# Four stages of a two-layer transformer kernel rebuilt: top-64 search, attention blend, banded attention, experts

## The chip, the cores and the metric

The kernel runs on one core of one Trainium2 chip. The metric is device time in microseconds (us) of one launch. The core has a matrix engine (TensorE, PE in the profile, with its weight loads as PEld), a vector engine (VectorE, DVE), a scalar engine (ScalarE, ACT), GpSimd (POOL) and the engine that issues DMAs (SyncE, SP). TensorE accumulates into PSUM, eight banks of 128 x 512 floats.

## The reference, cut to what matters

The input is one sequence of 2048 tokens of width 128. Each of the two layers has attention and a feed-forward part.

```python
# layer 0 attention: 16 query heads, 4 key heads of width 64, causal band of 64
scores = einsum('bqhd,bkhd->bhqk', q, k) / sqrt(64)
scores = where((i >= j) & (i - j < 64), scores, -inf)
y = einsum('bhqk,bkhd->bqhd', softmax(scores), v) ; x + y @ wo.T
# layer 0 feed-forward: top 2 of 16 experts (hidden 176, capacity 320) plus one shared expert
h = silu(x @ w_gate) * (x @ w_up) @ w_down
# layer 1 attention: 16 heads of width 8, no mask, 2048 x 2048 scores a head
dense  = softmax(attn) @ v
keep   = the 64 largest scores of each row           # lax.top_k(attn, 64)
sparse = softmax(where(keep, attn, -1e9)) @ v
out    = sigmoid(a) * dense + (1 - sigmoid(a)) * sparse
# layer 1 feed-forward: 8 experts in 2 groups
```

## The kernel before

The program is a chain of blocks, one function each; all engines meet at the end of a block. Inside a block each engine has an instruction list of its own, written out by hand, and engines wait for each other's semaphores, so the order on each engine is the order of the text. Tokens are handled in 16 tiles of 128 rows (`NT`) or 4 blocks of 512 (`NB`).

**Projection** (`window_project`). It makes q, k and v of layer 0. At its end, for each of 16 tiles, TensorE makes v once for the tile (L262) and once more for its upper 64 tokens (L263), and ScalarE copies both (L294, L295).

**Banded attention** (`window_attend`). A tile of 128 queries sees 192 keys (`SPAN`), 64 old and 128 current. The work of a tile is 8 units (`UN`) of two heads. A unit is, on TensorE: a bf16 matmul that puts the mask into PSUM (L393), two score matmuls of 64 rows x 128 queries against 192 keys (L398), four transposes of the probabilities (L409, L410), and four matmuls with v (L419 for the old keys, L420 for the current ones). VectorE takes the row maximum (L525), its negative times a scale (L530) and copies the turned probabilities (L496); ScalarE does the exponentials (L573) and copies the old part (L554). Once a tile the result is normalised (L507), turned (L434) and multiplied by `wo` (L442). TensorE issues the scores two units ahead.

**Experts** (`experts0`). The loop runs over 17 experts (the shared one first) and, inside, over 4 blocks of 512 tokens: 68 units. Three matmuls give gate and up (L717 to L719, float32, 512 columns), ScalarE applies silu, VectorE multiplies (L778, L779), eight small matmuls go down into token-major PSUM (L727, L728; one pair for each 128 tokens), and VectorE adds each 128 x 128 piece to x, times the token's routing weight (L787). Weights of an expert are loaded one expert ahead.

**Search** (`find_thresholds`). For each of 256 tiles (16 heads x 16 tiles of 128 rows) it looks for a value between the 64th and the 65th largest of 2048 scores a row. Scores are matmuls of bf16 parts (L1074, four of 512 columns for a row of 2048). A tile passes four steps, one head apart, and each step makes the scores again in PSUM: in steps 0 to 2 ScalarE counts the scores above a trial value with a Sign that sums its output (L1106, in halves of 1024), and in step 3 it pushes away the scores on the wrong side of the best trial value (L1112, Relu), VectorE combines (L1171) and takes the 8 nearest (L1141, MAX8). Step 0 also takes the row maximum (L1160). GpSimd turns counts into new trial values, 8 tiles at a time (L1208, L1211, L1214). Tiles that have a row whose 64th score isn't among those 8 are done again in full, one by one, by `rank_far_rows`: scores, then eight rounds of MAX8 (L1435) and MATCH_REPLACE8 (L1436).

**Blend** (`blend_heads`). For each head and each block of 512 queries, a group, it runs over 16 key chunks of 128. For a chunk, TensorE makes the scores less the row maximum (L1565) and the scores less the threshold (L1568), both bf16 with 512 columns; ScalarE takes exp (L1642) and VectorE keeps the exp where the second is not negative (L1702). Two float32 matmuls with the 32 padded columns of v add both to one PSUM bank, at partitions 0 and 32 for even chunks and 64 and 96 for odd ones (L1573, L1575). TensorE's text is, chunk by chunk, the two scores and then the v matmuls of the chunk three earlier (`LAG = 3`). Once a group ScalarE copies the bank (L1634) and TensorE adds up its parts (L1584).

Of the kernel before, what the change touches and what calls it, by code (L numbers as in the profile page):

```python
# [15 lines left out]
F32 = mybir.dt.float32  # L16
# [5 lines left out]
ds = bass.ds  # L22
# [24 lines left out]
Z0 = 1.8627  # L47
HAZ = 0.889
WINDOW = 7
KBIG = 1e20  # L50
# [22 lines left out]
def constants(nc, c, sem):  # L73

    ones_ready, picked = sem("const_ones"), sem("const_picked")
    with nc.Block() as block:
# [16 lines left out]
        def _(pool):  # L93
# [26 lines left out]

            for n in range(2):
                m = c["maskf"][:, n]
                pick(m, [[0, 2], [-1, SPAN]], WIN0, 1, ALU.is_ge, NEG)
                pick(m, [[0, 2], [1, SPAN]], -1, -1, ALU.is_ge, NEG)

            pick(c["maskf"][:, 0], [[0, 2], [1, SPAN]], -WIN0, 0, ALU.is_ge, NEG)
# [67 lines left out]
def window_project(nc, c, sem, ap, w, hn_t, ps):  # L194
# [6 lines left out]
    with ExitStack() as ctx:  # L201
# [20 lines left out]
        def _(pe):  # L222
# [35 lines left out]
            for i in range(NT):  # L258
                if i >= 2:
                    pe.wait_ge(v_moved, i - 1)  # L260
                o = ps[:, 6 + i % 2]
                pe.matmul(o[:, 0:256], hn_t[:, i * P:(i + 1) * P], wkv[:, 256:512], start=True, stop=True)  # L262
                pe.matmul(o[0:WIN0, 256:512], hn_t[:, i * P + WIN0:(i + 1) * P], wkv[:, 256:512],  # L263
                          start=True, stop=True).then_inc(v_ready, 1)

        @block.scalar
        def _(act):
# [24 lines left out]
            for i in range(NT):  # L292
                act.wait_ge(v_ready, i + 1)
                act.copy(w["v"][:, i], ps[:, 6 + i % 2, 0:256])  # L294
                act.copy(w["v_old"][:, i + 1], ps[0:WIN0, 6 + i % 2, 256:512]).then_inc(v_moved, 1)  # L295

        @block.vector
        def _(dve):
            dve.memset(w["v_old"][:, 0], 0.0)
# [31 lines left out]
def window_attend(nc, c, sem, ap, w, x, ps):  # L331

    UN = 8
    loaded, staged = sem("w_loaded"), sem("w_staged")
    s_ready, m_ready, nb_ready, p_ready = sem("w_scores"), sem("w_max"), sem("w_nbias"), sem("w_probs")
    t_ready, tc_taken, to_taken = sem("w_turned"), sem("w_curtaken"), sem("w_oldtaken")
    pv_done, rd_ready, y_ready = sem("w_weighed"), sem("w_rden"), sem("w_y")
    yt_ready, yt_taken, out_ready, out_taken = sem("w_ytr"), sem("w_ytt"), sem("w_out"), sem("w_outtaken")
    with ExitStack() as ctx:
# [5 lines left out]
        k_t = [sb(f"w_k{b}", [P, 2, SPAN]) for b in range(2)]  # L345
        v_cur = [sb(f"w_vc{b}", [P, 256]) for b in range(2)]
        v_old = [sb(f"w_vo{b}", [WIN0, 256]) for b in range(2)]
        probs = [sb(f"w_p{b}", [P, 2, SPAN]) for b in range(2)]
        pt_cur = [sb(f"w_ptc{b}", [P, 2, P]) for b in range(2)]
        pt_old = [sb(f"w_pto{b}", [WIN0, 2, P]) for b in range(2)]  # L350
        top = [sb(f"w_top{b}", [P, 2]) for b in range(2)]
        nbias = [sb(f"w_nb{b}", [P, 2]) for b in range(2)]
# [3 lines left out]
        ps_s, ps_t, ps_y, ps_z, ps_o = ps[:, 0:3], ps[:, 3:5], ps[:, 5:7], ps[:, 7], ps[:, 7]  # L356
        S_BANK = [u % 3 for u in range(UN)]
# [1805 lines left out]
```

## Time and profile before

| | us |
|---|---|
| median of 3 runs | 5863.15 (5830.35 to 5863.86) |
| span of the profiled execution | 5871.9 |

| busy over the span | PE | PEld | DVE | ACT | POOL |
|---|---|---|---|---|---|
| us | 4676.3 | 1784.6 | 3306.0 | 3284.6 | 1237.3 |
| share | 80% | 30% | 56% | 56% | 21% |

The profiled execution's own time is its span; what lies around it isn't in the profile. An engine's busy time is the union of its instructions; waits and DMA issues are not counted. The granted clock of TensorE stands as a share of its upper level (1.00 is 2.4 GHz, 0.50 is 1.2 GHz).

### The profile page before, as it was taken

Reading aid. Unit: us, or ns where it says so; the run is one execution under the profiler, and the core shown is the slowest. Engines: PE = TensorE matmul, PEld = TensorE weight load, DVE = VectorE, ACT = ScalarE, POOL = GpSimd, SP = SyncE. Lnnn points to the kernel's source line nnn. Section 1 sums busy time; section 2 is a strip of 40 time slices with the busy share of each in tenths; the row PEclk is TensorE's granted clock in tenths of the full one; section 3 lists DMA queues with packets and bytes.
Section 4 is the critical chain, followed back from the end, with each engine's and each line's share of the span. In section 5 each row is a group of like instructions: output and inputs, shape, how many; then the busy total and the mean of one; then the engine's idle time right before and its main releaser. Section 6 shows DMA issues by size and latency. Waiting matters only on the chain. (4 is left out here: it accounts for less than half of the span.)

```text
span 5871.9 us, 70889 instructions
## 1 busy us (share of the span) xinstructions
PE 4676.3 (80%) x16194; PEld 1784.6 (30%) x16194; DVE 3306.0 (56%) x4602; ACT 3284.6 (56%) x5695; POOL 1237.3 (21%) x4627
## 2 busy tenths in 40 slices
PE   6999998998466666666666666621999999999987
PEld 4677776555211111111111111100222222222234
DVE  3222222344547888888888888888444444444435
ACT  1222222111499999999999999930444444444431
POOL 0000000000354444444555555510000000000000
PEclk6555555998677777777777777755999999999998
DMA  0000000000340000000000000000000000000000
GB/s 13 4 0 0 0 0 4 12 9 8 62 90 0 0 0 0 0 0 0 0 0 0 0 0 0 0 0 15 7 13 6 12 6 12 6 12 6 6 8 19
DMA packets 24276, 49.04 MB, mean 8 GB/s; under 512 B 6144, under 2 KB 13872, under 8 KB 24080
## 3 DMA queue, kind: packets, MB, share of 16 engines
q1 hardware_dynamic: 24208, 48.24, 3.6%
q8 instruction: 30, 0.49, 0.0%
q14 instruction: 38, 0.31, 0.0%
HBM read 34.20 MB, written 14.02 MB: 8 GB/s over the span
## 5 line engine op out<-in xcount | busy, mean ns | idle before, releaser
L1074 PE MATMUL banks<-f_k,f_q 128*128 (+1 forms) x4096 | 1548.0, 519 | 845.1 <-DVE f_near_sb L1171 469.1
L1106 ACT ACTIVATE f_junk<-banks,f_nt 128x1024 bf16<-128x1024 f32 x1024 | 1148.3, 1172 | 26.2 <-PE banks L1074 24.6
L1702 DVE SCALAR_TENSOR_TENSOR b_em<-banks,b_e 128x512 f32<-128x512 f32 x1024 | 702.2, 691 | 818.0 <-ACT b_e L1642 817.9
L1642 ACT ACTIVATE b_e<-banks 128x512 f32<-128x512 f32 x1024 | 604.9, 598 | 884.3 <-PE banks L1565 884.3
L1074 PEld LDWEIGHTS banks<-f_k,f_q 128*128 (+1 forms) x4096 | 424.5, 117 | 1967.8 <-issue 1531.5
L1575 PE MATMUL banks<-b_em,b_v 128*32 128x512 f32 x2048 | 1002.6, 605 | 0.0
L1573 PE MATMUL banks<-b_e,b_v 128*32 128x512 f32 x2048 | 1002.2, 605 | 0.0
L1171 DVE SCALAR_TENSOR_TENSOR f_near_sb<-banks,f_sgn,f_rej 128x1024 f32<-128x1024 f32 x512 | 633.8, 1279 | 288.8 <-ACT f_rej L1112 287.5
L1160 DVE TENSOR_REDUCE f_maxhalf<-banks 128x1024 f32 (+1 forms) x512 | 601.8, 1219 | 170.6 <-ACT f_junk L1106 140.0
L1112 ACT ACTIVATE f_rej<-banks,f_biask,f_sgnk 128x1024 f32<-128x1024 f32 x512 | 595.4, 1231 | 50.2 <-PE banks L1074 49.8
L1106 ACT ACTIVATE f_junk<-banks,nt 128x1024 bf16<-128x1024 f32 x512 | 578.5, 1170 | 56.1 <-PE banks L1074 56.1
L1141 DVE MAX8 f_e<-f_near_sb 128x8 f32<-128x2048 f32 x256 | 585.0, 2285 | 2.1
L1565 PE MATMUL banks<-b_q,b_km 128*128 (+1 forms) x1024 | 398.1, 389 | 25.6 <-POOL b_v L1549 25.6
L1568 PE MATMUL banks<-b_q,b_kt 128*128 (+1 forms) x1024 | 388.8, 380 | 0.0
L496 DVE COPY w_ptc<-banks 128x256 f32<-128x256 f32 x128 | 54.3, 425 | 551.0 <-PE banks L410 551.0
L1565 PEld LDWEIGHTS banks<-b_q,b_km 128*128 128x128 bf16 x1024 | 103.2, 101 | 783.4 <-ACT b_e L1642 708.6
L1549 POOL COPY b_v<-v_all 128x128 f32 (+1 forms) x16 | 4.6, 288 | 1526.8 <-PE banks L1575 1350.5
L1106 ACT ACTIVATION_READ_ACCUMULATOR f_junk<-banks,f_nt x1024 | 271.5, 265 | 0.0
L554 ACT COPY w_pto<-banks 64x256 f32<-64x256 f32 x128 | 46.6, 364 | 385.0 <-DVE w_ptc L496 385.0
L1573 PEld LDWEIGHTS banks<-b_e,b_v 128*32 128x32 f32 x2048 | 132.6, 108 | 406.6 <-issue 379.9
L760 ACT ACTIVATE e_s<-banks 128x512 f32<-128x512 f32 x68 | 40.6, 597 | 350.5 <-PE banks L719 350.5
L398 PE MATMUL banks<-w_k,w_q 64*128 64x192 f32 x512 | 210.6, 564 | 0.0
(388 smaller groups left out, 5642.4 us busy)
## 6 DMA issues: line engine op xcount, KB each, us to landing
f_q<-parts_q SPq DMA_DIRECT2D x36, 128.0 KB
f_k<-parts_k SPq DMA_DIRECT2D x36, 128.0 KB
stacks_q<-f_q SPq DMA_DIRECT2D x4, 1152.0 KB
stacks_k<-f_k SPq DMA_DIRECT2D x4, 1152.0 KB
b_km<-stacks_k SPq DMA_DIRECT2D x16, 288.0 KB
b_q<-stacks_q SPq DMA_DIRECT2D x16, 288.0 KB
b_kt<-stacks_k SPq DMA_DIRECT2D x16, 288.0 KB
e_gu<-in_w_gu SPq DMA_DIRECT2D x17, 184.0 KB, 2.3
```

What stands on the lines that cost most here:

```text
L1074: last = pe.matmul(ps[:, 4 * (p % 2) + j], qs[:, ds(h, 1), ds(i * P, P)].rearrange("p a q -> p (a q)"), ks[:, ds(h, 1), j * BLK:(j + 1) * ...
L1106: act.activation(junk[p % 2][:, h * HALF:(h + 1) * HALF], half_row(p, h), ACT.Sign, bias=slot["nt"][s][:, ds(i, 1)] if s else nt0[:, ds(v ...
L1112: act.activation(rej[o][:, h * HALF:(h + 1) * HALF], half_row(p, h), ACT.Relu, bias=bias_k[:, ds(i, 1), h], scale=sgn_k[:, ds(i, 1)]).then ...
L1141: dve.max(e_tmp[o][:], near[:]).then_inc(ranked, 1)
L1160: dve.reduce_max(max_half[:, ds(i, 1), h], half_row(o * len(steps), h), AX_X).then_inc(dve_done, 1)
L1171: dve.scalar_tensor_tensor(out=near[:, hs], in0=half_row((o + 1) * len(steps) - 1, h), scalar=sgn[:, ds(i, 1)], in1=rej[o][:, hs], op0=ALU ...
L1565: pe.matmul(ps[:, j % 2], k_m[b][:, j * P:(j + 1) * P], r, start=True, stop=True).then_inc(m_ready, 1)
L1568: pe.matmul(ps[:, 2 + j % 4], k_th[b][:, j * P:(j + 1) * P], r, start=True, stop=True).then_inc(t_ready, 1)
L1573: pe.matmul(ps[g:g + 32, 6], v9[b][:, j], e[j % KEPT][:], start=(j < 2), stop=(j >= UN - 2))
L1575: pe.matmul(ps[g + 32:g + 64, 6], v9[b][:, j], em[j % KEPT][:], start=(j < 2), stop=(j >= UN - 2)).then_inc(pv_done, 1)
L1642: act.activation(e[j % KEPT][:], ps[:, j % 2], ACT.Exp).then_inc(exp_done, 1)
L1702: dve.scalar_tensor_tensor(out=em[j % KEPT][:], in0=ps[:, 2 + j % 4], scalar=0.0, in1=e[j % KEPT][:], op0=ALU.is_ge, op1=ALU.mult).then_in ...
```

## The change

- Projection: the second v matmul and its copy go. The masks are built for blocks of 64.
- Banded attention: queries go in blocks of 64, so that each sees exactly 128 keys. A unit has a 256-column mask matmul, four score matmuls (64 rows x 64 queries x 128 keys; the two blocks write PSUM partitions 0 to 63 and 64 to 127), two transposes instead of four, one copy instead of two, and four v matmuls with 64 query columns. Scores go three units ahead, with rings of four; normalising is done in halves of a tile; GpSimd stages v in two layouts.
- Experts: the loops change places (blocks outside, 17 experts inside), all weights are loaded at the start and stay. Routing weights are split into three bf16 parts and turned once; for each unit a bf16 matmul spreads an expert's weights over all partitions, VectorE multiplies the silu output by them, and the down matmuls are two of 512 columns that add up over the experts in one PSUM bank. A block's sum is copied, turned back and added to x once.
- Search: a tile's scores are made once and moved to SBUF by VectorE, which takes the row maximum in the same instruction. ScalarE counts three times over the 2048 scores in SBUF; the trial values come tile by tile from 14 GpSimd instructions on one column; the last count's signs stay as bf16. TensorE then makes the scores again in PSUM and adds to them a multiple of the signs and a constant, which pushes every score above the trial value far down. VectorE takes MAX8 of eight parts of 256, and of those 64 candidates the largest 16. The last count must lie between 49 and 64. A tile with a row where it doesn't, or where a part may hide a candidate, goes to `rank_far_rows`, which reads the scores from PSUM.
- Blend: four chunks make a batch: scores of the four, then the eight v matmuls of the batch before.

```diff
@@ window_project
-                pe.matmul(o[:, 0:256], hn_t[:, i * P:(i + 1) * P], wkv[:, 256:512], start=True, stop=True)
-                pe.matmul(o[0:WIN0, 256:512], hn_t[:, i * P + WIN0:(i + 1) * P], wkv[:, 256:512],
+                pe.matmul(ps[:, 6 + i % 2, 0:256], hn_t[:, i * P:(i + 1) * P], wkv[:, 256:512],
@@ window_attend, tensor
                 for m, slot in enumerate(slots(u)):
                     ch = slot // 2
-                    last = pe.matmul(o[:, m * SPAN:(m + 1) * SPAN], q_t[b][r, ch], k_t[b][r, ch // 4],
-                                     start=False, stop=(m == 1), skip_group_check=True)
+                    for blk in range(2):
+                        rows = slice(blk * WIN0, (blk + 1) * WIN0)
+                        last = pe.matmul(o[rows, m].rearrange("p (g j) -> p g j", g=2),
+                                         q_t[b][r, ch, rows], k_t[b][r, ch // 4, 0:(3 - blk):(2 - blk)],
+                                         start=False, stop=True, skip_group_check=True)
...
-                    pe.transpose(o[:, m, 1], probs[u % 2][:, m, WIN0:SPAN], c["ident"][:])
-                    last = pe.transpose(o[0:WIN0, m, 0], probs[u % 2][:, m, 0:WIN0], c["ident"][:])
+                    last = pe.transpose(ps_t[u % 2][:, m * P:(m + 1) * P], probs[u % RING][:, m], c["ident"][:])
...
-                    pe.matmul(o, pt_old[u % 2][:, m], v_old[b][:, kv * HD0:(kv + 1) * HD0], start=True, stop=False)
-                    last = pe.matmul(o, pt_cur[u % 2][:, m], v_cur[b][:, kv * HD0:(kv + 1) * HD0],
-                                     start=False, stop=True)
+                    for blk, v in enumerate((v_one[b], v_two[b])):
+                        rows = slice(blk * WIN0, (blk + 1) * WIN0)
+                        last = pe.matmul(ps_y[slot // 8][rows, (slot % 8) * HD0:(slot % 8 + 1) * HD0],
+                                         pt[u % 2][:, m, rows], v[:, kv * HD0:(kv + 1) * HD0], start=True, stop=True)
@@ window_attend, vector (take copies 128x256 once; norm runs at u == 7 and u == 3)
+                        dve.reduce_max(top[u % RING][:], ps_s(b, u), AX_X).then_inc(m_ready, 1)
+                        if not (at_start and u < LOOK):
+                            take(k - LOOK, (u - LOOK) % 2)
@@ experts0
+                pe.matmul(spread_bank, sel[:, n - 1], w_t[:, b * BLK:(b + 1) * BLK], start=True, stop=True
...
+                pe.matmul(out_bank, wd0[:, n], h0[k % 2][:], start=(n == 0), stop=False, skip_group_check=True)
+                pe.matmul(out_bank, wd1[:, n], h1[k % 2][:], start=False, stop=(n == N - 1), skip_group_check=True
...
+                    dve.tensor_tensor(s1[k % 2][:], spread_bank[0:F0R], s1[k % 2][:], ALU.mult).then_inc(scaled, 1)
+                    dve.tensor_tensor(s0[k % 2][:], spread_bank, s0[k % 2][:], ALU.mult).then_inc(scaled, 1)
...
                 dve.tensor_tensor(h1[k % 2][:], o[64:64 + F0R, 2], s1[k % 2][:], ALU.mult)
...
                 dve.tensor_tensor(h0[k % 2][:], o[:, 1], s0[k % 2][:], ALU.mult).then_inc(h_ready, 1)
@@ find_thresholds, tensor
+            def fill_near(h, i, first):
+                t = NT * h + i
+                for j in range(NB):
+                    if not first:
+                        pe.wait_ge(near_read, LISTS * t - LISTS + 2 * j + 2)
+                    pe.matmul(ps[:, NB + j], reject[:], ones[:].to_broadcast([P, BLK]), start=True, stop=False,
+                              skip_group_check=True)
+                pe.wait_ge(c2_done, t + 1)
+                for j in range(NB):
+                    pe.matmul(ps[:, NB + j], reject[:], sign[i % RING][:, j * BLK:(j + 1) * BLK], start=False, stop=False,
+                              skip_group_check=True)
+                for j in range(NB):
+                    score(NB, h, i, j, False).then_inc(near_filled, 1)
+            def run(h, first=False, last=False):
+                for i in range(NT):
+                    if i >= 3:
+                        fill_near(h, i - 3, first and i == 3)
...
+                    if i + 1 < NT:
+                        fill_scores(h, i + 1, False)
@@ find_thresholds, scalar: in each turn i
+                        count2(h, i - 3)
...
+                        count1(h, i - 1, first and i == 1)
...
+                    count0(h, i, first and i == 0)
@@ find_thresholds, vector
+            def move(t):
+                dve.wait_ge(s_filled, t + 1)
+                if t >= RING:
+                    dve.wait_ge(near_filled, NB * (t - RING + 1))
+                dve.tensor_scalar(s[t % RING][:], ps[:, 0:NB].rearrange("p a k -> p (a k)"), 1.0, None, ALU.mult, ALU.max,
+                                  accum_out=mx_all[:, t:t + 1]).then_inc(s_moved, 1)
...
+                dve.max(cand[t % 2][:, 8 * n:8 * n + 8],
+                        ps[:, NB + n // 2, (n % 2) * PART:(n % 2 + 1) * PART]).then_inc(near_read, 1)
...
+            for t in range(H1 * NT + GROUP + 4):
+                near, done = t - 3, t - 4
+                g, n = (t - GROUP - 4) // GROUP, 2 * ((t - GROUP - 4) % GROUP)
+                if 0 <= done < H1 * NT:
+                    limit(done)
+                    rank(done, 0)
+                for j in range(LISTS):
+                    if 0 <= near < H1 * NT:
+                        largest(near, j)
+                    if j == 1 and g >= 0 and n < STEPS:
+                        settle(g, n)
+                    if j == 2 and 0 <= done < H1 * NT:
+                        drop(done)
+                    if j == 5 and g >= 0 and n + 1 < STEPS:
+                        settle(g, n + 1)
+                if t + 1 < H1 * NT:
+                    move(t + 1)
+                if 0 <= done < H1 * NT:
+                    rank(done, 1)
@@ find_thresholds, gpsimd: step1 (4 instructions, one pow), step2 (10, one pow)
+                tt(u[:], u[:], minus1[:], ALU.pow)
...
+            for t in range(H1 * NT + 1):
...
+                if t < H1 * NT:
+                    step1(t)
+                if t:
+                    step2(t - 1)
@@ rank_far_rows
-                then(dve.tensor_copy(work[:], ps[:, 4:8].rearrange("p a s -> p (a s)")))
@@ blend_heads, tensor
+    M_BANK, T_BANK, SUM_BANK = (0, 1, 2, 0), (3, 4, 5, 7), 1
...
+                if not early:
+                    pe.wait_ge(exp_done, k)
+                for c in range(3):
+                    if M_BANK[c] == SUM_BANK and after_sums is not None:
+                        pe.wait_ge(od_taken, after_sums + 1)
+                    shifted(k_m[b], M_BANK[c], c, m_ready)
+                if not early:
+                    pe.wait_ge(mask_done, k)
+                for c in range(3):
+                    shifted(k_th[b], T_BANK[c], c, t_ready)
+                pe.wait_ge(exp_done, k + 1)
+                shifted(k_m[b], M_BANK[3], 3, m_ready)
+                shifted(k_th[b], T_BANK[3], 3, t_ready)
             def weigh(k, b, j):
+                pe.wait_ge(exp_done, k + BATCH)
+                for c in range(BATCH):
+                    if c % 2 == 0:
+                        pe.wait_ge(mask_done, k + c + 2)
+                    g, n = 64 * (c % 2), j + c
...
+                    pe.matmul(ps[g:g + 32, 6], v9[b][:, n], e[n % KEPT][:], start=at_first, stop=at_last)
+                    last = pe.matmul(ps[g + 32:g + 64, 6], v9[b][:, n], em[n % KEPT][:], start=at_first, stop=at_last)
```

## Rows read from the trace of the kernel before

**Rows 1.** Windows by stage: length, busy us of each engine (instructions), granted clock, DMA.
```profile
201.00:980.00 779.00, 774.72 (x2560) 560.77 (x2560) 163.19 (x449) 201.00 (x672) 31.40 (x59) 0.50 0.00 0
...
1010.00:1445.00 435.00, 427.11 (x1496) 245.73 (x1496) 173.29 (x411) 74.07 (x137) 0.00 (x0) 0.93 0.04 11
...
1561.00:3905.00 2344.00, 1547.92 (x4096) 424.44 (x4096) 1854.93 (x1813) 2259.39 (x3584) 1138.43 (x4491) 0.73 0.04 7
3905.00:4070.00 165.00, 6.66 (x14) 1.62 (x14) 139.13 (x114) 0.18 (x1) 5.88 (x22) 0.50 0.00 0
...
4100.00:5647.00 1547.00, 1545.08 (x6656) 318.55 (x6656) 726.10 (x1165) 635.81 (x1088) 4.47 (x16) 1.00 0.03 8
```

**Rows 2.** Timeline of TensorE in banded attention, one unit: start, length, engine, line.
```profile
499.81 0.53 PE L393 MATMUL banks<-maskb,identb 128*128 128x384 bf16 x1
...
500.27 1.65 PE L398 MATMUL banks<-w_k,w_q 64*128 64x192 f32 x4
...
501.85 0.47 PE L409 MATMUL banks<-ident,w_p 128*128 128x128 f32 x1
...
502.89 0.69 PE L419 MATMUL banks<-w_vo,w_pto 64*128 64x64 f32 x2
...
503.51 0.69 PE L420 MATMUL banks<-w_vc,w_ptc 128*128 128x64 f32 x2
```

**Rows 3.** Timeline of TensorE in the blend.
```profile
4609.29 0.39 PE L1565 MATMUL banks<-b_q,b_km 128*128 x1
...
4610.26 0.62 PE L1573 MATMUL banks<-b_e,b_v 128*32 128x512 f32 x1
...
4610.28 0.62 PE L1575 MATMUL banks<-b_em,b_v 128*32 128x512 f32 x1
...
4610.31 0.11 PEld L1575 LDWEIGHTS banks<-b_em,b_v 128*32 128x32 f32 x1
...
4610.71 0.59 PE L1573 MATMUL banks<-b_e,b_v 128*32 128x512 f32 x1
...
4611.26 0.39 PE L1565 MATMUL banks<-b_q,b_km 128*128 x1
...
4614.30 1.07 PE L1584 MATMUL banks<-sumsel,b_pvs 128*128 128x18 f32 x8
```

**Rows 4.** Timeline of TensorE in the experts, one unit.
```profile
1026.50 1.13 PE L717 MATMUL banks<-hn_t,e_gu 128*128 128x512 f32 x2
...
1029.18 0.39 PE L727 MATMUL banks<-e_da,e_h 128*128 128x128 f32 x2
...
1032.41 1.12 PE L717 MATMUL banks<-hn_t,e_gu 128*128 128x512 f32 x2
```

**Rows 5.** Timeline of ScalarE in the search.
```profile
1750.53 1.57 ACT L1106 ACTIVATE f_junk<-banks,f_nt 128x1024 bf16<-128x1024 f32 x1
...
1751.62 1.57 ACT L1106 ACTIVATE f_junk<-banks,nt 128x1024 bf16<-128x1024 f32 x1
```

**Rows 6.** Instruction groups by form: count | busy us, mean ns of one.
```profile
L1433 DVE COPY f_near_sb<-banks 128x2048 f32<-128x2048 f32 x3 | 6.9, 2291 | 12.0 <-PE banks L1396 12.0
L652 DVE MAX8 r_t<-r_l 128x8 f32<-128x16 f32 x16 | 1.3, 161 | 0.0
L1423 DVE MAX8 far_last<-far_left 1x8 f32<-1x256 f32 x3 | 1.2, 417 | 2.0 <-issue 1.2 <-DVE thr L1440 0.8
L1435 DVE MAX8 far_top<-f_near_sb 128x8 f32<-128x2048 f32 x24 | 55.1, 2295 | 0.8
...
L1106 ACT ACTIVATION_READ_ACCUMULATOR f_junk<-banks,f_nt x1024 | 271.5, 265 | 0.0
...
L1208 POOL TENSOR_TENSOR f_t_d<-f_t_d,f_minus 128x8 f32<-128x8 f32 x64 | 106.1, 1658 | 5.3
L169 POOL TENSOR_TENSOR n0rs<-n0var,powm 128x16 f32<-128x16 f32 x1 | 2.9, 2902 | 12.4 <-DVE n0var L159 12.4
...
L263 PE MATMUL banks<-p_wkv,hn_t 128*64 128x256 f32 x32 | 10.3, 404 | 0.0
```

More of the change, by code:

```diff
@@ L542, in _ @@
                 pair(t, False)
-            take_cur(UN * NT - 1, 1)
-            norm(NT - 1, 1)
+            for u in range(UN - LOOK, UN):
+                take(UN * (NT - 1) + u, u % 2)
+            norm(NT - 1, 1, 1)
             add_out(NT - 2)
@@ L765, in _ @@
-            with act.Fori(1, E0 + 1) as n:
-                for j in range(NB):
-                    unit(NB * n + j, j, False)
+                o = ps[:, 3 * (k % 2):3 * (k % 2) + 3]
+                act.activation(s0[k % 2][:], o[:, 0], ACT.Silu)
+                act.activation(s1[k % 2][:], o[0:F0R, 2], ACT.Silu).then_inc(silu_done, 1)
+            silu(0)
+            for q in range(4):
+                act.wait_ge(w_turned, q + 1)
+                act.copy(w_t[:, q * BLK:(q + 1) * BLK], ps[0:PARTS, 6 + q % 2]).then_inc(w_taken, 1)
@@ new lines, in tb @@
+        def tb(name, shape, dt=F32):
+            return search.enter_context(nc.sbuf_tensor(name, shape, dt))
+        s = [tb(f"f_s{b}", [P, T]) for b in range(RING)]
+        sign = [s[b][:].bitcast(BF16)[:, 0:T] for b in range(RING)]
+        unused = [tb(f"f_unused{b}", [P, T], BF16) for b in range(2)]
+        reject = tb("f_reject", [P, P], BF16)
+        ones = tb("f_ones", [P, 1], BF16)
+        cand = [tb(f"f_cand{b}", [P, 8 * LISTS]) for b in range(2)]
+        ranks = tb("f_rank", [P, DEPTH])
@@ new lines, in score, with fill_scores @@
+            def score(bank, h, i, j, alone):
+                return pe.matmul(ps[:, bank + j], qs[:, ds(h, 1), i * P:(i + 1) * P].rearrange("p a q -> p (a q)"),
+                                 ks[:, ds(h, 1), j * BLK:(j + 1) * BLK].rearrange("p a q -> p (a q)"),
+                                 start=alone, stop=True, skip_group_check=not alone)
+            def fill_scores(h, i, first):
+                if not first:
+                    pe.wait_ge(s_moved, NT * h + i)
+                for j in range(NB):
+                    last = score(0, h, i, j, True)
+                last.then_inc(s_filled, 1)
@@ new lines, in count2, with run @@
+            def count2(h, i):
+                t = NT * h + i
+                act.wait_ge(t2_ready, t + 1)
+                act.activation(sign[i % RING], s[i % RING][:], ACT.Sign, bias=nt0[:, ds(t, 1)],
+                               accum_out=c2[:, ds(t, 1)]).then_inc(c2_done, 1)
+            def run(h, first):
+                for i in range(NT):
+                    if i >= 3:
+                        count2(h, i - 3)
+                    elif not first:
+                        count2(h - 1, NT + i - 3)
+                    if i >= 1:
+                        count1(h, i - 1, first and i == 1)
+                    elif not first:
+                        count1(h - 1, NT - 1, False)
+                    count0(h, i, first and i == 0)
@@ L1355, in find_thresholds @@
+            two(sd0[:], sd0[:], 4.0 * AIM * STEP, 0.0, ALU.mult, ALU.add)
+            for t in range(H1 * NT + 1):
+                if t % NT == 0:
+                    pool.sem_clear(chain)
+                    count[0] = 0
+                if t < H1 * NT:
+                    step1(t)
+                if t:
+                    step2(t - 1)
         search.close()
-        rank_far_rows(nc, c, sem, qs, ks, dist_all, thr, near, ps)
-def rank_far_rows(nc, c, sem, qs, ks, dist, thr, work, ps):
+        rank_far_rows(nc, c, sem, qs, ks, sd0, thr, ps)
```

980 lines of the change are left out of this document (428 added, 552 removed).

## The prediction

> **What bounds the kernel now.** I read the windows by stage first, because the page's shares are means over stages with different limits. Four stages hold 5270 of the 5872 us of the span, and each has another limit [rows 1]. In banded attention (779 us) TensorE is busy wall to wall at the lower clock, 0.50, while DVE and ACT work a quarter of the time. In the experts (435 us) TensorE is again full, at 0.93. In the search (2344 us, and 165 more for the tiles done again) ACT is the full engine, 2259 us, with DVE second. In the blend (1547 us) TensorE is full at clock 1.00, with ACT and DVE under half. So the text of each stage's limiting engine sets its time, and the second thing to read is the timeline of that engine, for what one unit costs. The span is 9 us above the median of the runs (5863); I make the sum on the span and take 9 off.
>
> **Banded attention.** There are 128 units of 779/128 = 6.09 us. A unit now [rows 2]: mask 0.46 (to the first score), scores 1.58, four transposes 1.04, then pairs with v at 0.62, four of them 2.46 (a float32 matmul is two passes, hence x2 and x4); 0.55 is left as the share of the output work. A pass of 512 float32 columns takes 0.45 at clock 1.00 (4610.26 to 4610.71) [rows 3], so 128 columns take 0.22 at 0.50 and 64 take 0.11. A v pass of 0.31 is thus 0.11 of columns and 0.20 of loading 128 weight columns that nothing hides; 64 weight columns should load in 0.10.
>
> After, the mask has 256 columns instead of 384. Four bf16 scores of 512 columns take 0.97 at clock 1.00 (from 4609.29) [rows 3], so 128 columns at 0.50 are 0.11, and the mask takes 0.35. Two transposes take 0.52. The scores are four matmuls, eight passes of 128 columns; the two query blocks write different halves of the PSUM partitions. Whether halves run side by side is the open cost. The blend shows it for quarters: at 4610.26 to 4610.28 four v matmuls with 32 weight columns each start within 0.02 us of one another, and their second passes follow 0.45 later [rows 3]. If halves do the same, the scores are 4 x 0.22 plus a first load, 1.0, and the v matmuls 4 x (0.11 + 0.10), with one change of shape, 0.95. Then a unit is 0.35 + 1.0 + 0.52 + 0.95 + 0.55 = 3.4. If not, scores are 8 x 0.32 = 2.56, v is 8 x 0.21 = 1.68, and a unit is 5.66. I take the first, because its row is the same kind of matmul, and add 0.4 for waits and changes of shape: 3.8. That is 486 us, with 12 of start and tail 498: **281 less** (42 to 350).
>
> What hides the rest: DVE per unit is now 163/128 = 1.3 us, ACT 1.6; both fall or stay, and three units ahead cover the chain of maximum, bias, exp and copy (about 3 us) beside 11 us. GpSimd's extra pieces have a whole tile, 30 us, beside them. The copy of unit k-3 stands behind the maximum of unit k on DVE; TensorE's v matmuls wait for that copy, issued a unit earlier.
>
> By the Trainium skill (TensorE: Matmul & The Clock Gate, Part 3, The mechanism) weight loads run beside matmuls only where they go to other row groups; both blocks use the same rows, so by that rule the loads stand in line. The trace disagrees: a load for all 128 rows starts at 4610.31, inside the passes that run from 4610.26 to 4610.71 [rows 3]. By the rule the sum would end near 4550.
>
> **Experts.** A unit is 5.91: three up matmuls 2.68, 0.89 each, and eight small pairs 3.23 [rows 4]. After: five float32 matmuls of 512 columns, 4.45, and one bf16 of 0.22 with a change of shape, 0.07: 4.74. DVE has four products instead of two and no adds; its work was 173/68 = 2.5 us a unit and becomes about 2.9, still inside 4.7. There is one bank for the spread weights: its matmul waits for both products of the unit before, which end two matmuls earlier. Weights are now wanted in the first block at one expert per 4.7 us; before, it was one per 4 x 5.91 = 24, and no row shows the faster rate, so I keep 0 to 20 us for that and take 0. Splitting and turning the routing weights, once, and four turns back: 22. 68 x 4.74 + 22 = 344 against 435: **91 less** (70 to 105).
>
> **Search.** ACT, per tile: three counts of 2048 in place of six of 1024 and two Relus. The spacing of 1024 is 1.09 [rows 5]; a 512-column exp takes 635.8/1088 = 0.58 [rows 1], so 512 more columns cost at most 0.51 and a count at most 2.1, three 6.3 (5.8 if the columns run at the faster rate that 1.09 hides).
>
> DVE, per tile: the move is a PSUM copy of 2048, 2.29 (L1433) [rows 6], with a row maximum in it. No DVE row has such an output; the nearest is ACT's accumulator read, 0.265, which there mostly ran under the next instruction, so I take 0.1 (0 to 0.27). Eight MAX8 of 256: 0.417 each (L1423), but sixteen of 16 columns with a mean of 0.161 took 1.3 us (L652), 0.08 less each, as they overlap; so 2.7 to 3.3, I take 2.9. Six small instructions between 0.16 and 0.42: 1.2 (1.0 to 2.3). Sum 6.5 (6.0 to 7.9).
>
> The VectorE page of the Trainium skill (VectorE: DVE Perf Modes, Two Vector instructions with no wait between them) counts an operation that writes its accumulator as two instructions; by it the move has the extra piece, up to 256 x 0.27 = 69 us. No run here shows it on DVE.
>
> GpSimd: 14 instructions on one column. pow takes 1.66 for 8 columns and 2.90 for 16 [rows 6], so 0.57 for one; the other twelve at the stage's mean of 1138/4491 = 0.25, with 0.08 of wait each: 5.3 us. It fits, but only if pow does shrink; at 1.66 each it would be 7.5. TensorE: 16 matmuls a tile, 3.5 us at clock 1.00 and 6.9 at 0.50; the clock was 0.73, so some 4.8.
>
> The chain of one tile is long (move, count, step, count, step, count, signs, MAX8), but the rings are four deep: count 2 of tile t-3 lies on ACT between counts of t-1 and t, so step 1 has 2 us and step 2 over 6. The MAX8s of a tile start about 2 us after their signs and come a full turn later on DVE. So DVE is the bound, at 6.5, with ACT at its heels. 256 x 6.5 = 1664, and 25 to fill and drain.
>
> Tiles done again: 24 MAX8 of 2048, eight rounds each, so three now (L1435) [rows 6], 46 us of DVE each (139/3) [rows 1]. Working the new rule through on the reference's inputs in plain arithmetic leaves three rows in three tiles. So it stays, less one copy of 2.3 each: 150. In all 1664 + 25 + 150 = 1839 against 2509: **670 less** (300 to 800).
>
> **Blend.** A group is 24.2 us now (1547/64). A batch after: eight scores, four of which with the change of shape took 0.97 (4609.29 to 4610.26), so 1.9; and eight v matmuls in two rounds of four, of which one round with the change back took 1.00 (to 4611.26), so 1.9 [rows 3]. 3.8 a batch, four batches and the sums of 1.07: 16.3, times 64 is 1041, with a start 1047: **500 less**. DVE's chain in a batch, four masks of 0.7 (726/1024) [rows 1] after a threshold score of about 0.45, is 3.3, inside 3.8; ACT's four exps are 2.4. TensorE waits for the last exp and, three scores later, for the last mask of the batch before; both are done while its v matmuls run. With waits that don't fit, 60 more.
>
> **Projection.** The second v matmul, 10.3 us of passes on the end of the stage (L263) [rows 6]: **10 less**. Mask building moves within a microsecond: 0.
>
> **Sum.** 281 + 91 + 670 + 500 + 10 = 1552. 5872 - 1552 - 9 = 4311, say 4310 us.
>
> **Rivals.**
> - *Halves don't overlap in banded attention.* For it: v passes there never hid a load [rows 2]. Against: rows 3. 5.66 a unit, +240: 4550. Chance 0.15.
> - *The clock of banded attention rises to 1.00.* The stage sat at 0.50 with TensorE full; the experts, as full, sat at 0.93 [rows 1]. Passes halve, then ACT and DVE bound a unit near 2.0: -230, 4080. Chance 0.15.
> - *The search is slower*, because small DVE instructions wait for each other, or pow doesn't shrink: 7.6 a tile, +280: 4590. Chance 0.16.
> - *The quarters don't fill in the blend*, because v matmuls wait for masks one by one: two rounds become four, 64 x 4 x 1.9 = +486: 4800. Chance 0.04.
> - *Slower than before: tiles done again.* One bad row among 128 costs a tile, 44 us. From 35 extra tiles on the gain is gone; all 256 would be +11 ms. For it: three counts, where the last must land between 49 and 64, are less than what was there. Against: the count of three above. Chance 0.03.
>
> **How the numbers follow.** The forecast holds 0.47. The range reaches the first three rivals and takes in the search's bounds from 6.0 to 7.6: 4080 to 4640; the last two, and two bad cases at once, stay out. Only the last rival is slower: 0.03; within 1% (about what a measurement can tell here) 0.01; faster 0.96.
>
> **What would show it.** In banded attention, two score passes that start together, units of 3.8 us, clock 0.50. In the experts, units of 4.7 with DVE waiting. In the search, DVE moves 6.5 apart with hardly a gap, ACT with small ones, 24 MAX8 in the tiles done again. In the blend, four v matmuls starting within 0.05 us, and batches of 3.8. Wrong would be: TensorE waiting for DVE in the blend, GpSimd full in the search, or another count of tiles done again.

## The result, and the profile after

The changed kernel takes 3920.3 us (median of four runs, 3912.2 to 3927.6) where the kernel before, on the same chip, took 5863.5. Over the fast runs alone the ratio is 0.674 (95% interval 0.669 to 0.679), so it isn't the quotient of these two medians. The forecast of 4310 had the direction right and is 390 us too high, and its range ended at 4080. The profiled execution has a span of 3925.7 us; the sum of the prediction, on spans, was 4320. By stage, in us:

| stage | before | predicted | after |
|---|---|---|---|
| projection of banded attention | 172 | 162 | 176.5 |
| banded attention | 779 | 498 | 255 |
| experts | 435 | 344 | 370 |
| search | 2344 | 1689 | 1558 |
| tiles done again | 165 | 150 | 136 |
| blend | 1547 | 1047 | 1006 |
| all the rest | 430 | 430 | 424 |

Windows of the main stages of the changed kernel: length, busy us of TensorE, its weight loads, DVE, ACT and GpSimd (instructions), granted clock, DMA. The first three lines are banded attention; the third is its end.

```profile
206.50:252.70 46.20, 45.88 (x326) 31.49 (x327) 16.52 (x57) 18.78 (x74) 5.75 (x13) 0.50 0.01 1
252.70:449.00 196.30, 196.10 (x2425) 146.30 (x2424) 126.12 (x400) 121.81 (x467) 36.56 (x78) 1.00 0.00 1
449.00:461.50 12.50, 8.73 (x68) 7.27 (x68) 2.80 (x8) 1.70 (x5) 0.00 (x0) 0.86 0.00 0
490.00:860.00 370.00, 358.33 (x779) 121.28 (x776) 187.14 (x287) 78.60 (x145) 0.00 (x0) 0.98 0.05 13
977.00:2535.00 1558.00, 1145.64 (x4019) 404.82 (x4099) 1455.34 (x4331) 1527.52 (x1536) 1080.89 (x3585) 0.92 0.06 11
```

Held against [rows 1], two stages stand out. Banded attention, at clock 0.50 from end to end before, now sits at 0.50 for 46 us and at 1.00 for the next 196, with TensorE busy all the time in both parts. In the search ACT is the full engine (1528 of 1558 us), not DVE (1455).

TensorE's timeline where the clock of banded attention rises. Line 457 is the output projection of the first tile.

```profile
247.11 0.69 PE L428 MATMUL banks<-ident,w_p 128*128 128x128 f32 x2
247.59 0.42 PE L411 MATMUL banks<-maskb,identb 128*128 128x256 bf16 x1
247.94 1.12 PE L418 MATMUL banks<-w_k,w_q 64*64 64x128 f32 x8
248.99 0.69 PE L437 MATMUL banks<-w_v,w_pt 128*64 128x64 f32 x8
249.62 3.51 PE L457 MATMUL banks<-w_wo,w_yyt 128*128 128x128 f32 x16
252.96 0.38 PE L428 MATMUL banks<-ident,w_p 128*128 128x128 f32 x2
253.18 0.27 PE L411 MATMUL banks<-maskb,identb 128*128 128x256 bf16 x1
253.38 0.65 PE L418 MATMUL banks<-w_k,w_q 64*64 64x128 f32 x8
253.97 0.45 PE L437 MATMUL banks<-w_v,w_pt 128*64 128x64 f32 x8
254.35 0.44 PE L428 MATMUL banks<-ident,w_p 128*128 128x128 f32 x2
```

A unit before the projection is 2.51 (247.11 to 249.62): transposes 0.48, mask 0.35, scores 1.05, v 0.63. One after it is 1.39 to 1.45. The same instructions, and the projection's 16 passes stand between.

One unit of the experts on TensorE:

```profile
650.63 1.13 PE L722 MATMUL banks<-hn_t,e_gu 128*128 128x512 f32 x2
651.59 1.02 PE L723 MATMUL banks<-hn_t,e_gu 128*112 128x512 f32 x2
652.45 1.02 PE L724 MATMUL banks<-hn_t,e_gu 128*128 128x512 f32 x2
653.40 0.39 PE L734 MATMUL banks<-e_wt,e_sel 48*128 48x512 bf16 x1
653.72 1.13 PE L742 MATMUL banks<-e_h,e_da 128*128 128x512 f32 x2
654.77 1.12 PE L743 MATMUL banks<-e_h,e_db 48*128 48x512 f32 x2
655.83 0.70 PE L722 MATMUL banks<-hn_t,e_gu 128*128 128x512 f32 x1
```

The unit is 5.20, not 4.74. Where the row count stays at 128 a float32 matmul takes 0.86 (651.59 to 652.45); beside a change to or from 48 rows it takes 0.95 to 1.06, and the bf16 one 0.32.

The groups of the search by form (count | busy us, mean ns of one | idle before):

```profile
L1179 DVE MAX8 f_cand<-banks 128x8 f32<-128x256 f32 x2048 | 763.8, 419 | 90.3 <-PE banks L1062 83.5 <-remote 4.4
L1171 DVE TENSOR_SCALAR_CACHE_REDUCE f_s<-banks 128x2048 f32<-128x2048 f32 x256 | 581.8, 2273 | 37.2 <-PE banks L1062 37.2
L1134 ACT ACTIVATE f_s<-f_s,nt 128x2048 bf16<-128x2048 f32 x256 | 509.1, 1988 | 3.7 <-POOL nt L1317 3.6
```

Three counts of 1.99 (the other two, L1120 and L1128, have the same mean) are 5.96 us a tile, and ACT is idle for only 30 of the 1558 us, 7 of them behind GpSimd. DVE's move and eight MAX8 are 2.27 + 2.98 = 5.25, and all of DVE is 1455/256 = 5.7.

The blend on TensorE, one batch:

```profile
3200.60 0.82 PE L1540 MATMUL banks<-b_q,b_km 128*128 128x512 bf16 x3
...
3202.43 0.62 PE L1563 MATMUL banks<-b_e,b_v 128*32 128x512 f32 x1
3202.44 0.62 PE L1564 MATMUL banks<-b_em,b_v 128*32 128x512 f32 x1
3202.45 0.62 PE L1563 MATMUL banks<-b_e,b_v 128*32 128x512 f32 x1
3202.45 0.62 PE L1564 MATMUL banks<-b_em,b_v 128*32 128x512 f32 x1
...
3204.29 0.60 PE L1540 MATMUL banks<-b_q,b_km 128*128 128x512 bf16 x2
```

Four v matmuls start within 0.02 us and a batch is 3.69 long, as forecast (3.8).

### The profile page after: what moved, and what is told of

Same layout as the page of the kernel before. It is cut to its first block and busy times, and to the rows that moved or that the text cites. A ratio compares the mean times of both kernels' runs of the same rounds, so it can differ in the third digit from the quotient of the medians.

```text
span 3925.7 us, 57639 instructions
## 1 busy us (share of the span) xinstructions
PE 3132.4 (80%) x15490; PEld 1303.0 (33%) x15698; DVE 2820.9 (72%) x6991; ACT 2419.2 (62%) x3511; POOL 1184.8 (30%) x3736
## 5 line engine op out<-in xcount | busy, mean ns | idle before, releaser
L1179 DVE MAX8 f_cand<-banks 128x8 f32<-128x256 f32 x2048 | 763.8, 419 | 90.3 <-PE banks L1062 83.5
L1171 DVE TENSOR_SCALAR_CACHE_REDUCE f_s<-banks 128x2048 f32<-128x2048 f32 x256 | 581.8, 2273 | 37.2 <-PE banks L1062 37.2
L1062 PE MATMUL banks<-f_k,f_q 128*128 (+1 forms) x2003 | 555.5, 422 | 63.4 <-DMA f_k<-parts_k 50.6
L1120 ACT ACTIVATE f_unused<-f_s,nt 128x2048 bf16<-128x2048 f32 x256 | 509.0, 1988 | 54.5 <-DVE f_s L1171 54.4
L1079 PE MATMUL banks<-f_ones,f_reject 128*128 128x512 bf16 x1016 | 375.5, 387 | 207.8 <-DVE f_cand L1179 196.3
L1134 ACT ACTIVATE f_s<-f_s,nt 128x2048 bf16<-128x2048 f32 x256 | 509.1, 1988 | 3.7 <-POOL nt L1317 3.6
L1128 ACT ACTIVATE f_unused<-f_s,f_b1s 128x2048 bf16<-128x2048 f32 x256 | 509.0, 1988 | 3.2 <-POOL f_b1s L1299 3.2
L1563 PE MATMUL banks<-b_e,b_v 128*32 128x512 f32 x2048 | 490.6, 598 | 0.0
L1564 PE MATMUL banks<-b_em,b_v 128*32 128x512 f32 x2048 | 490.6, 598 | 0.0
L1083 PE MATMUL banks<-f_s,f_reject 128*128 128x512 bf16 x996 | 298.3, 424 | 180.2 <-ACT f_s L1134 177.2
```

What stands on the lines that cost most here:

```text
L1062: return pe.matmul(ps[:, bank + j], qs[:, ds(h, 1), i * P:(i + 1) * P].rearrange("p a q -> p (a q)"), ks[:, ds(h, 1), j * BLK:(j + 1) * BL ...
L1079: pe.matmul(ps[:, NB + j], reject[:], ones[:].to_broadcast([P, BLK]), start=True, stop=False, skip_group_check=True)
L1120: act.activation(unused[0][:], s[i % RING][:], ACT.Sign, bias=nt0[:, ds(t, 1)], accum_out=c0[:, i:i + 1]).then_inc(c0_done, 1)
L1128: act.activation(unused[1][:], s[i % RING][:], ACT.Sign, bias=b1[:, i:i + 1], accum_out=c1[:, i:i + 1]).then_inc(c1_done, 1)
L1134: act.activation(sign[i % RING], s[i % RING][:], ACT.Sign, bias=nt0[:, ds(t, 1)], accum_out=c2[:, ds(t, 1)]).then_inc(c2_done, 1)
L1171: dve.tensor_scalar(s[t % RING][:], ps[:, 0:NB].rearrange("p a k -> p (a k)"), 1.0, None, ALU.mult, ALU.max, accum_out=mx_all[:, t:t + 1]) ...
```

## The experiments

Each is the changed kernel with one edit, unless it says otherwise. Runs without an interval are single runs with a profile.

**after_again.** The changed kernel unedited, four runs on the chip that halves_in_turn, full_rows and half_count ran on.

> The changed kernel, for comparison on the same chip: 3920 us, with banded attention 242 us long (granted clock 0.50 for the first 46 us, 1.00 from then on) and the experts 370. If the rise of the clock in banded attention is a matter of chance, a run should show it elsewhere or not at all, and be up to 140 us longer.

3911.9 us (3911.0 to 3927.5). Clock 0.50 from the first mask at 193.0 to 240.9, then 1.00: the rise is no accident of one execution. Here it comes 1.3 us after the end of the first projection (235.8 to 239.6), not in its middle.

**one_of_eight.** What raises the clock: the projection, or the units?

```
-                for ch in range(8):
+                for ch in range(1):
                     last = pe.matmul(ps_o[:, 0:D], y_t[:, ch], wo[:, ch], ...)
```

> The output projection of banded attention is left to one of its eight matmuls (seven eighths of it are left out). In the changed kernel the granted clock rose in the middle of the first projection, whose 16 passes follow one another without a gap. Theory A, that projection raises the clock: the rise comes much later or never; at 0.50 the units take 2.5 + 0.3 and the stage some 350 us, the whole 4000. Theory B, the units raise it: the rise comes 40 to 60 us after the stage begins as before, and the stage is 16 x 14 passes of 0.105 shorter, about 25 us: 3895.

The stage's window (columns as in the windows above):

```profile
207.00:567.00 360.00, 357.14 (x2591) 246.28 (x2591) 136.09 (x463) 142.22 (x544) 41.88 (x90) 0.50 0.00 0
```

Theory A: no rise at all, in 360 us of units without a gap, an eighth of the projection among them. The whole took 4217 us because seven tiles instead of three were done again (other inputs reach the search), some 180 us that say nothing of the clock.

**halves_in_turn.** Does the clock, or the stage's length, hang on the order of the two blocks?

```
-                for m, slot in enumerate(slots(u)):
-                    for blk in range(2):
+                for blk in range(2):
+                    for m, slot in enumerate(slots(u)):
```

> In banded attention the two query blocks' score and v matmuls no longer alternate; each block's two stand together, so that the halves of TensorE's columns work one after the other. Theory A, the clock rises with halves that work side by side: the granted clock stays at 0.50 through the stage; a unit is 0.35 mask, 0.48 transposes, eight score passes of 0.21 and 0.2 (1.9), eight v passes of 0.107 and 0.2 (1.05), with 0.44 of output work 4.2 us; 128 of them are 540, and the whole 3920 + 298 = 4218 us. Theory B, the clock rises whatever the order: after 46 us as now, then units of 2.3; a stage of 315, the whole 3993. Theory C, the order in the program doesn't matter, because passes of different halves pair up anyway: 3920.

3918.2 us, theory C; the stage kept its rise and, within 3 us, its length. Windows that begin ahead of one unit's eight score passes, on their line alone; the count in the second column is of passes begun by the window's end:

```profile
347.30:347.37 0.07, 0.01 (x1) 0.01 (x1) 1.00 0.00 0
347.30:347.38 0.08, 0.02 (x2) 0.02 (x2) 1.00 0.00 0
347.30:347.53 0.23, 0.17 (x3) 0.17 (x5) 1.00 0.00 0
347.30:347.54 0.24, 0.18 (x4) 0.18 (x6) 1.00 0.00 0
```

Passes still start in twos, 0.01 apart, though the program now has all of one block's ahead of the other's. In the trace's records the two of a pair read the keys with different strides, so they are one of each block. So this edit didn't take the overlap away, and a second one was needed.

**halves_apart.** The halves parted by full-width work.

```
+                        for half in range(2):
+                            scores(k + LOOK, ..., (half,))   # mask with half 0
+                            weigh(k - 2, ..., (half,))
+                            if half == 0:
+                                turn(k, u, at_start and u < 2)
```

> The two query blocks' matmuls in banded attention are parted by full-width work: mask, scores and v matmuls of the first block, the two transposes, then scores and v matmuls of the second block (v one unit later than before, so that nothing waits for it). In the run where only the order within scores changed, the halves still started 13 ns apart, so each half takes its own matmuls as they come; now they can't. Theory A, the clock rises because halves work side by side: 0.50 through the stage; a unit is 0.35 + 0.48 + 8 x 0.21 + 8 x 0.107 + 0.3 of changes = 3.7, with output 4.1; 525 us instead of 242, the whole 4200. Theory B, the clock rises without that too: 47 us at 0.50, then units of 2.05; a stage of 285, the whole 3960.

4064.7 us. TensorE's timeline of one unit, then the stage's two windows:

```profile
401.60 0.45 PE L441 MATMUL banks<-w_v,w_pt 128*64 128x64 f32 x4
401.98 0.28 PE L412 MATMUL banks<-maskb,identb 128*128 128x256 bf16 x1
402.19 0.65 PE L419 MATMUL banks<-w_k,w_q 64*64 64x128 f32 x4
402.77 0.45 PE L441 MATMUL banks<-w_v,w_pt 128*64 128x64 f32 x4
```
```profile
207.00:277.20 70.20, 69.93 (x315) 46.64 (x316) 17.56 (x57) 18.82 (x74) 5.68 (x13) 0.50 0.00 1
277.20:600.00 322.80, 319.69 (x2488) 229.74 (x2487) 128.75 (x406) 123.92 (x470) 36.58 (x78) 1.00 0.00 0
```

Theory B on the clock: it rose at 277.2, again inside the first projection (274.8 to 278.0), without any overlap. On the size the estimate was too low: four passes of one half take the 0.58 that eight took side by side, so a unit at 1.00 is 2.49, not 2.05. Overlap of the halves is worth 1.05 us a unit at 1.00, some 140 us in all (from the first mask to the end of the last projection 396 us, where the changed kernel takes 254), and the rise doesn't need it.

**two_fours.** The diff also joins the projection, which before came as four matmuls after one unit and four after the next. Cut again:

```
-                    project(n)
+                    project(n, range(4))
+                elif u == 7:
+                    project(n, range(4, 8))
```

> The changed kernel with the output projection of banded attention cut in two as the kernel before has it: four matmuls (8 passes) after one unit and four after the next, in place of eight (16 passes) in one piece. Theory A, the unbroken 16 passes raise the clock: now it stays at 0.50 through the stage, 128 units of 2.51 and some 0.45 of output work, 380 us in place of 242, the whole 3912 + 138 = 4050. Theory B, the units and the projections in any arrangement raise it: rise after some 50 us, no change in the time.

3926.3 us. The stage up to the rise, then the second tile's two half projections:

```profile
193.00:264.90 71.90, 71.90 (x510) 50.01 (x511) 24.91 (x86) 27.67 (x108) 8.25 (x18) 0.50 0.00 1
```
```profile
261.04 2.08 PE L458 MATMUL banks<-w_wo,w_yyt 128*128 128x128 f32 x8
...
265.18 1.16 PE L458 MATMUL banks<-w_wo,w_yyt 128*128 128x128 f32 x8
```

The rise comes at 264.9, 72 us after the first mask and between these two, not with the first tile's two. Between the theories, nearer to B: in these units the two halves do raise it, one tile later. From the first mask to the end of the last projection the stage takes 271 us, where after_again, which starts it at the same time, takes 253. So in the changed kernel the joining of the projection is worth only 18 us.

**before_in_one.** The same edit the other way round, in the kernel before, and nothing else.

```
                 elif u == 6:
-                    project(n, range(4))
-                elif u == 7:
-                    project(n, range(4, 8))
+                    project(n, range(8))
```

> The kernel before, with its output projection in one piece of eight matmuls and nothing else changed. Theory A, the unbroken 16 passes raise the clock in these units too: 0.50 until the first projection, some 85 us, then 1.00 and units of 3.1 to 3.3 in place of 6.09; a stage of 85 + 114 x 3.2 = 450 in place of 779, the whole 5850 - 330 = 5520. Theory B, it takes the shorter passes of the new units as well: 0.50 throughout, 5850.

5625 us, against 5768 to 5889 in eight runs of the kernel before beside it. The stage's windows:

```profile
216.00:305.60 89.60, 89.58 (x286) 63.56 (x286) 18.82 (x52) 25.01 (x85) 3.04 (x7) 0.50 0.00 1
305.60:387.60 82.00, 81.64 (x322) 60.46 (x320) 20.26 (x56) 24.87 (x84) 4.34 (x8) 0.63 0.00 1
387.60:670.90 283.30, 281.36 (x1655) 209.43 (x1654) 106.14 (x293) 127.80 (x432) 23.85 (x44) 1.00 0.00 0
670.90:742.00 71.10, 67.47 (x303) 51.38 (x301) 16.98 (x47) 21.82 (x72) 0.00 (x0) 0.69 0.00 1
```

Theory A in kind: from the first mask to the end of the last projection the stage took 526 us where it took 778. The clock rose at 305.6, 1.5 us after the end of the first projection (300.4 to 304.1), but in the old units it fell again after 10 us, twice, and rose again 1.4 to 1.5 us after the next projections, before it held for 283. That is why the stage gave 252 and not 330.

**first_only.** Do the units hold the clock once it is up?

```
-                for ch in range(8):
+                for ch in range(8 if first else 1):
```

> The whole projection for the first tile of banded attention alone, one matmul of eight for the others (the rest of their projection is left out). Theory A, one unbroken projection raises the clock and the units hold it: 1.00 from some 47 us on to the end of the stage, which takes 242 less 15 x 14 x 0.105 = 220 us. Theory B, each projection raises the clock anew, and without the next one it falls: 0.50 for most of the stage, some 340 us. The search may have other tiles to do again, 45 us each.

```profile
207.00:253.20 46.20, 46.01 (x327) 31.62 (x328) 16.64 (x57) 18.78 (x74) 5.50 (x12) 0.50 0.00 1
253.20:434.00 180.80, 178.55 (x2275) 127.79 (x2274) 128.67 (x406) 122.47 (x469) 36.60 (x78) 1.00 0.00 1
```

Theory A: after one whole projection, 181 us at 1.00 of the very units that never left 0.50 in one_of_eight. 3805 us in all, of which nothing more is read, as part of the work is gone.

**band_alone.** The kernel before with the new banded attention only.

> The kernel before with the new banded attention alone (its projection and masks with it). Theory A, the stage's gain is its own: it takes 240 to 245 us, clock 0.50 for 47 us and then 1.00, every other stage as before, and the whole is 5832 - 537 = 5295. Theory B, the rise of the clock needs something else of the change: the stage takes 380 us at 0.50, the whole 5433.

5335 us, 40 above theory A's figure, which was worked out from another chip's 5832; beside this run the kernel before took 5885, so the gain is 550 where 537 was forecast. By the trace it is theory A: 0.50 for 44.8 us, then 1.00, and 253 us from the first mask to the end of the last projection. The stage's gain needs nothing else of the change.

**full_rows.** The experts' 48-row operands in 128 rows.

```
-        w_t, sel = sb("e_wt", [PARTS, T], BF16), sb("e_sel", [PARTS, E0, P], BF16)
+        w_t, sel = sb("e_wt", [P, T], BF16), sb("e_sel", [P, E0, P], BF16)   # likewise e_db, e_h1
+                pool.memset(t, 0.0).then_inc(zeroed, 1)
```

> The experts' three operands of 48 rows (the down weights' second part with its hidden values, and the picker with the routing weights) get 128 rows, the added ones zero. Theory A, every change between 48 and 128 rows leaves a weight load unhidden (a unit took 5.20 us where five float32 matmuls of 0.86 and one bf16 matmul of 0.21 are 4.5): units of 4.5 to 4.6, 68 x 0.65 = 44 less, and the whole 3876 us, at clock 1.00. Theory B, the 0.7 is the wait for the hidden values, or belongs to the end of any accumulated matmul: units of 5.2, no change.

3868.9 us (3863.3 to 3882.7), 43 less than after_again on the same chip. From one unit:

```profile
655.64 1.02 PE L733 MATMUL banks<-hn_t,e_gu 128*128 128x512 f32 x2
656.50 0.38 PE L743 MATMUL banks<-e_wt,e_sel 128*128 128x512 bf16 x1
656.71 1.02 PE L751 MATMUL banks<-e_h,e_da 128*128 128x512 f32 x2
```

Theory A: 0.86 for a float32 matmul, 0.21 for the bf16 one, 4.5 a unit, although the two padded matmuls now load 80 rows of zeros.

**warm_rows.** full_rows, and the gap ahead of banded attention filled.

```
+            for _ in range(14):
+                pe.matmul(ps_o[:, 0:D], c["ident"][:], c["ident"][:], start=True, stop=True)
             pe.wait_ge(loaded, 16)
```

> The experts with 128 rows, and 14 matmuls of the unit matrix (28 passes, into a bank that is free) while TensorE waits 3.9 us for the first tile's operands of banded attention. The clock was 1.00 in the v matmuls just before, and fell 2 us after they had ended. Theory A, with the gap filled it stays at 1.00 and the units hold it: the first 47 us shrink to some 27, the whole 3869 - 20 = 3849. Theory B, the units don't hold it before the first projection: 0.50 for 45 us as before, 3869 to 3872.

```profile
193.50:424.20 230.70, 227.46 (x2802) 168.81 (x2800) 145.75 (x463) 141.51 (x544) 41.85 (x90) 1.00 0.00 1
```

Theory A: clock 1.00 from the first mask on, and 3846.7 us (3843.8 to 3863.1), 0.667 of before with an interval of 0.662 to 0.672. It ran on another chip than full_rows; the traces show the gain in the stage itself, 234.5 us from the first mask to the end of the last projection where full_rows takes 253.5. This is the fastest version of the study, and it leaves out nothing of the reference.

**half_count.** Which engine is next in the search.

```
-                act.activation(unused[1][:], s[i % RING][:], ACT.Sign, ...)
+                act.activation(unused[1][:, 0:T // 2], s[i % RING][:, 0:T // 2], ACT.Sign, ...)
```

> In the search the second count goes over half of the columns (the thresholds are then not the right ones), and the tiles that are done again are always the first three. ScalarE's work per tile falls from 5.97 to 4.98 us. Theory A, ScalarE alone bounds the search and VectorE is close behind (5.67 us busy in a tile): the moves come 5.7 to 5.8 us apart, 256 x 0.2 = 50 to 70 less, the whole 3860 us, VectorE full. Theory B, as predicted, VectorE's instructions cost 6.5 with the waits between them and it is the bound: moves 6.0 apart as now, no change. Theory C, the chain of counts and steps sets the pace with its latencies: 5.0 us a tile, 250 less.

3878.9 us. A thousand us of the search, the changed kernel and then this one:

```profile
1300.00:2300.00 1000.00, 745.63 (x2626) 263.99 (x2679) 948.92 (x2823) 998.51 (x1005) 707.23 (x2346) 0.93 0.00 0
```
```profile
1300.00:2300.00 1000.00, 764.89 (x2771) 266.64 (x2769) 976.34 (x2924) 916.87 (x1039) 726.92 (x2424) 0.95 0.00 0
```

Theory A: DVE is now the full engine, and 173 moves fall into the 1000 us where 168 did, 5.78 us a tile for 5.95. From the first move to the last the search takes 1474 us where it took 1522: 48 less, just under the 50 to 70 expected, as the step is 0.17 and not 0.2. The 33 us between the whole times (3911.9 and 3878.9) understate it, because this run reached banded attention at 207 us and the runs at 3912 reach it at 193 (see the last section).

## Why the prediction missed

**Banded attention: the step that failed is "units of 3.8 us, clock 0.50".** It is 243 us of the 394 between the forecast span and the measured one, and has two parts. At 0.50 the stage with the whole projection would take, by an estimate, some 360 + 46 = 406 (one_of_eight, and 16 x 14 passes of 0.207 put back), where 498 was forecast: 92. Mask, scores and transposes came out nearly as summed (0.35, 1.05 and 0.48). The v matmuls took 0.63 and not 0.95, because from the second pair of passes on their loads are hidden (the pairs start 0.11 apart, the time of 64 columns alone), and the 0.4 for waits wasn't there. The Trainium skill (TensorE: Matmul & The Clock Gate, Part 3, The mechanism) lets loads run beside matmuls only in other row groups. The trace of after speaks against it, as that of before did: eight v passes on the same rows, each with its load, take 0.38 at clock 1.00.

The other 151 us are the clock: the prediction carried the 0.50 of the old stage over to the new one. The rise had been listed as a rival at 0.15, on the ground that the experts sat at 0.93, with nothing named that would raise it here, and with a wrong bound (ACT and DVE at 2.0; TensorE is still full, at 1.4 and some output work). What the runs show:

- The new units with an eighth of the projection stay at 0.50 (one_of_eight).
- With the projection's 16 passes in one piece the clock rises, inside the first projection or within 1.6 us of its end, in the new units (after, after_again, band_alone, halves_apart) and in the old (before_in_one).
- With the projection cut in two it rises a tile later in the new units (two_fours) and not once in the first 765 us of the old [rows 1].
- Once up, the new units hold it with an eighth of the projection (first_only); the old ones not always.

So it is the projection's passes that raise the clock, and the new units let it rise and hold it more easily than the old. The diff also joins the projection, in a few lines inside what the prediction counted as "0.55 is left as the share of the output work" and never opened. That edit alone is worth 252 us of the stage in the old kernel, but not in the changed one: undone there, it costs 18.

**Search: DVE's 6.5 was mis-sized; a tile takes 5.95, which is 0.55 x 256 = 141 us less, and the stage is 131 shorter than forecast.** The move (2.27) and the eight MAX8 (2.98) came as forecast. The rest of DVE, the six small instructions at 1.2 and 0.1 for the accumulator, adds 0.4 to its busy time: they run partly under one another and under the MAX8. So DVE needs 5.7 to 5.8 (half_count), ACT's three counts at 1.99 are 5.96, and the bound is ACT, within 0.2 of DVE. GpSimd's one-column pow is 0.55 (0.57 was forecast), and the tiles done again are three. The accumulator read does count as an instruction of its own, as the Trainium skill says (VectorE: DVE Perf Modes, Two Vector instructions with no wait between them). The trace has 256 of them at 83 ns, 21 us of an engine that isn't the bound.

**Experts: one "change of shape, 0.07" was four, and 0.7 in all.** 26 us too little was forecast. full_rows takes the changes away and the 0.7 with them. The price could be had from the prediction's own row: its eight small pairs of passes in 3.23 are 0.40 each, of 128 and 48 rows in turn, where two passes of 128 columns take 0.22. The Trainium skill (TensorEngine Tiling (Array Packing), Key Properties) has it that a change of tiling mode drains the engine. If 48 and 128 rows are two modes, these rows fit that, and give the price, 0.1 to 0.2 us a change.

**Blend: right.** Quarters fill, TensorE bounds, batches 3.69 for 3.8: 41 us less. **Projection:** the second v matmul went with its 10 us; the stage was longer all the same in the profiled execution, and 14 us shorter than there in after_again, by the clock (last section).

**The range** let each case move alone. The clock (151), the units at 0.50 (92) and the search (131) missed to the same side, and the clock with either of the other two leaves the range at its low end.

**Open:** why the old units let the clock fall twice and then held it for 283 us, and why two half projections raise it among the new units and not among the old. The halves stand 2.1 to 2.2 us apart in two_fours and 5.2 us apart in the kernel before (287.6 to 292.8); whether that is the reason, no run here tells.

## What to carry to other kernels

When a stage sits at the lower clock, don't carry that clock over to the changed stage, and price both levels. Look in the diff for anything that changes how TensorE's full-width passes stand together, even a few lines of output work: joining eight matmuls took 252 us off banded attention in the old kernel. Test such an edit both ways, too: in the changed kernel the same joining was worth 18. Count every change of row count between matmuls, and try padding with zeros, which here saved 43 us. Small instructions on DVE that follow one another are to be priced by their spacing, and ranges of terms with a common sign must be allowed to fall together.

## What the hardware showed unexpectedly

- At the start of banded attention the granted clock followed what TensorE did just before: 1.00 from 194.7 in a run of v projection passes, 0.50 from 204.9, two us after their end with TensorE idle, 0.50 through 45 us of units, 1.00 from 252.7 inside the projection. With the gap filled it stayed at 1.00 (warm_rows).
- TensorE kept busy from wall to wall isn't by itself at the higher level: 360 us of units at 0.50 in one_of_eight, 181 us of the same units at 1.00 in first_only.
- Matmuls on the two column halves ran side by side whichever order the program gave them, 0.01 us apart; with full-width work between them (halves_apart) they no longer did.
- Runs of the changed kernel lie 14 us apart in two groups (some 3912 and 3927 us), and so do the first masks of banded attention in the profiles (193.0 in after_again, 206.8 in after). The difference is made in the projection ahead of it and goes with its clock: from 80 to 193 us the mean granted clock was 0.61 in after_again and 0.50 in after.
